# Reordering the last stage of a two-layer transformer kernel: final normalisation first, first net layer as two accumulated products

### Which function is being tuned?

```python
xn = _layernorm(x)
x = x + L0_attn(xn) + L0_ffn(xn)     # 16 heads, causal; the long part
xn = _layernorm(x)                   # the second layer's norms
x = x + L1_attn(xn) + L1_ffn(xn)

def L1_ffn(x):
    gf = global_net(x.mean(over tokens))        # three small layers, one number
    out = x
    for _ in range(3):                          # cycles
        h = gelu(out @ w1 + b1); h = gelu(h @ w2 + b2); h = gelu(h @ w3 + b3)
        tf = sigmoid(h @ w4 + b4)
        coupling = 0.1 + adaptive_range * (0.7 * gf + 0.3 * tf - 0.5) * 2
        out = out + coupling * twist(out)       # twist swaps halves of the features, with signs
    return out
```

### What was edited?

`norm` of the last head no longer has `normalised(0)` ahead of it on VectorE; chunk 0 is normalised after the turn, chunks 1 and 2 after the statistics of chunk 3. TensorE makes all transposes of chunks 0 to 2 after the last output product. In cycles 1 and 2 of the net the first layer is the sum of two products with the same weights, accumulated in its bank: one with the base `S0`, one with the product `TH`. The sum of both comes behind all four products on VectorE; the next base waits for the first layer that read the old one.

```diff
 def layer_1(n):
                     pe.wait_ge(x1t_copied, n + 1)
                     pe.wait_ge(*((normed, H * NCH - 1), (normed, H * NCH), (acc_ready, PAIRS * NCH - 1),
                                  (acc_ready, PAIRS * NCH))[c])
-                else:
-                    pe.wait_ge(*moved(n // NCH - 1, c))
-                pe.matmul(NB[c], mat(CW1), (XNT if n < NCH else COS)[:, cs], start=True, stop=True).then_inc(layer1, 1)
+                    pe.matmul(NB[c], mat(CW1), XNT[:, cs], start=True, stop=True).then_inc(layer1, 1)
+                    return
+                done = n - NCH + 1
+                pe.wait_ge(th_ready, done)
+                pe.wait_ge(s0_ready, done)
+                pe.matmul(NB[c], mat(CW1), S0[:, c, :], start=True, stop=False)
+                pe.wait_ge(prod_ready, done)
+                pe.matmul(NB[c], mat(CW1), TH[:, c, :], start=False, stop=True).then_inc(layer1, 1)
...
 def ends(w):                                   # TensorE
-                if w == FIRST_TRANSPOSES:
+                if w == TOTAL + OUT_LAG - 1:
                     transposed(0)
                     transposed(1)
-                if w == TOTAL + OUT_LAG - 1:
                     transposed(2)
                     layer_1(0)
                     layer_1(1)
...
 def slot(w):                                   # VectorE
-                if w == TOTAL:
-                    normalised(1)
                 first, second = WORKS[w]
                 works(first)
...
-                if w == TOTAL - 1:
+                if w == FIRST_TRANSPOSES:
                     reciprocals(0, 12)
                     normalised(0)
-                if w == FIRST_TRANSPOSES:
-                    normalised(2)
-                    token_sum(0)
                 for kind, c, e, _ in first:
                     if kind == "out" and e == H - 1:
                         stats(c)
+                if w == TOTAL + OUT_LAG - 1:
+                    normalised(1)
+                    normalised(2)
+                    token_sum(0)
...
 def base(cyc, c):
                 if cyc:
                     v.wait_ge(*moved(cyc - 1, c))
+                    v.wait_ge(layer1, cyc * NCH + c + 1)
...
 def product(cyc, c):
-                return v.scalar_tensor_tensor(out=TH[:, c, :], in0=TH[:, c, :], scalar=TC[:, 1:2], in1=TW[:, cs],
-                                              op0=ALU.mult, op1=ALU.mult)
-            def step(cyc, c):
-                link(product(cyc, c))
+                v.scalar_tensor_tensor(out=TH[:, c, :], in0=TH[:, c, :], scalar=TC[:, 1:2], in1=TW[:, cs],
+                                       op0=ALU.mult, op1=ALU.mult).then_inc(prod_ready, 1)
+            def add(cyc, c):
+                v.wait_ge(prod_ready, cyc * NCH + c + 1)
                 v.wait_ge(s0_ready, cyc * NCH + c + 1)
                 v.tensor_tensor(COS[:, c * CH:(c + 1) * CH], S0[:, c, :], TH[:, c, :], ALU.add).then_inc(cn_out, 1)
             base(0, 0)
             base(0, 1)
-            step(0, 0)
-            step(0, 1)
+            product(0, 0)
+            product(0, 1)
             for c in (2, 3):
                 base(0, c)
-                step(0, c)
+                product(0, c)
+            for c in range(NCH):
+                add(0, c)
...
             for c in range(NCH):
-                step(1, c)
+                product(1, c)
+            for c in range(NCH):
+                add(1, c)
...
 def slot(w):                                   # ScalarE
                 if w == FIRST_TRANSPOSES:
-                    for c in range(NCH - 1):
-                        x1_copy(c)
+                    x1_copy(0)
                     x1_standard(12, NT, NCH)
+                    x1_copy(1)
+                    x1_copy(2)
```

More of the change, by code:

```diff
@@ L322, in build @@
         h1_ready, h2_ready, h3_ready, th_ready = sem("h1_ready"), sem("h2_ready"), sem("h3_ready"), sem("th_ready")
-        s0_ready, biased = sem("s0_ready"), sem("biased")
+        s0_ready, prod_ready, biased = sem("s0_ready"), sem("prod_ready"), sem("biased")
         swapped_in, cn_out = [sem(f"swapped_in{c}") for c in range(NCH)], sem("cn_out")
@@ L729, in plus @@
             def plus(part, c):
-                pe.wait_ge(*((s0_ready, (CYCLES - 1) * NCH + c + 1) if part is S0 else moved(CYCLES - 1, c)))
+                pe.wait_ge(s0_ready if part is S0 else prod_ready, (CYCLES - 1) * NCH + c + 1)
                 for t in range(4):
@@ L1350, in _ @@
             for c in range(NCH):
-                product(2, c).then_inc(cn_out, 1)
+                product(2, c)
             v.wait_ge(biased, NCH)
```

### Where does the old version spend its time?

How to read it: one execution, slowest core, us unless ns; L and a number is a source line. 1 busy time by engine, 2 the same in 40 slices (tenths; PEclk the granted TensorE clock), 3 DMA queues, 4 the chain that set the end, 5 groups by cost and what they waited for, 6 DMA issues and landing times.

```text
span 780.3 us, 24617 instructions
## 1 busy us (share of the span) xinstructions
PE 734.4 (94%) x9822; PEld 490.9 (63%) x9822; DVE 644.5 (83%) x1557; ACT 499.6 (64%) x914; POOL 613.8 (79%) x519
## 2 busy tenths in 40 slices
PE   4779988999999999999999999999999999999777
PEld 2335655766676666666776677666766677767434
DVE  7888788888989898888888898889898977683584
ACT  6755656466666676666656666766667666667554
POOL 1256989599988998799979998899989998989000
PEclk9889999999999999999999999999999999999999
DMA  9260122402042021412240204112330222000224
GB/s 265 63 158 29 36 77 55 103 36 69 30 105 61 29 83 48 105 42 70 56 110 30 69 30 114 52 42 71 78 88 30 82 62 64 3 2 3 55 59 103
DMA packets 34770, 52.00 MB, mean 67 GB/s; under 512 B 7264, under 2 KB 13024, under 8 KB 34656
## 3 DMA queue, kind: packets, MB, share of 16 engines
q1 hardware_dynamic: 34656, 50.43, 24.3%
HBM read 6.30 MB, written 1.05 MB: 9 GB/s over the span
## 4 chain that ended last, share of the span: by engine, by line
PE 77%; DVE 15%; ACT 3%; issue 3%; SPq 1%; DMA 1%; ACTq 0%; DVEq 0%
PE WK L602 13%; PE ST L624 13%; PE ST L625 13%; PE OO L644 7%; PE OO L642 7%; PE OO L646 7%; DVE MP L1109 4%; DVE WK L1105 2%; PE WK L654 2%; PE ST L628 2%; PE WK L611 1%; PE WK L590 1%; PE WK L591 1%; PE WK L592 1%; PE WK L678 1%
## 5 line engine op out<-in xcount | busy, mean ns | idle before, releaser
L1436 ACT ACTIVATE PR<-ST,SX 128x512 f32<-128x512 f32 (+3 forms) x640 | 382.8, 622 | 203.8 <-PE ST L625 123.0
L1625 POOL TENSOR_TENSOR PL<-PR 128x1024 f16<-128x1024 f32 x192 | 361.1, 1898 | 58.9 <-ACT PR L1436 57.6
L1109 DVE TENSOR_REDUCE MP<-WK 128x1 f32<-128x512 f32 x384 | 261.1, 686 | 63.7 <-PE WK L602 62.2
L642 PE MATMUL OO<-LS,PR 128*128 128x65 f16 x2176 | 231.6, 193 | 0.4 <-POOL PL L1630 0.2
L644 PE MATMUL OO<-LS,PR 128*128 128x64 f16 x2176 | 231.1, 193 | 0.0
L646 PE MATMUL OO<-LS,PL 128*128 128x65 f16 x2176 | 230.6, 192 | 0.0
L602 PE MATMUL WK<-KK,QS 128*128 128x512 f16 (+3 forms) x640 | 222.2, 349 | 5.1 <-DVE MP L1109 3.3
L624 PE MATMUL ST<-QS,KK 128*128 128x512 f16 (+3 forms) x640 | 222.9, 348 | 1.7 <-ACT PR L1436 1.5
L625 PE MATMUL ST<-QM,KL 65*128 65x512 f16 (+3 forms) x640 | 224.2, 351 | 0.0
L642 PEld LDWEIGHTS OO<-LS,PR 128*128 128x128 bf16 x2176 | 202.2, 97 | 28.1 <-POOL PL L1630 0.6
L644 PEld LDWEIGHTS OO<-LS,PR 128*128 128x128 bf16 x2176 | 200.7, 97 | 23.4 <-issue 0.6
(11 more groups left out here) (260 smaller groups left out, 808.4 us busy)
## 6 DMA issues: line engine op xcount, KB each, us to landing
RSW<-RA SPq DMA_DIRECT2D x112, 128.0 KB, 2.0
KK<-SG SPq DMA_DIRECT2D x62, 128.0 KB, 2.3
QS<-SG SPq DMA_DIRECT2D x60, 128.0 KB, 2.3
QM<-SG SPq DMA_DIRECT2D x30, 128.0 KB, 2.4
KL<-SG SPq DMA_DIRECT2D x30, 128.0 KB, 2.3
SG<-COS SPq DMA_DIRECT2D x16, 128.0 KB, 2.3
X<-x SPq DMA_DIRECT2D x4, 256.0 KB, 3.8
COS<-cosT SPq DMA_DIRECT2D x2, 512.0 KB, 6.2
```

The lines of the kernel that those rows point to most:

```text
L642: pe.matmul(o, PH[:, b, j, ts], LS[:, k0 + j, 0:L + 1], start=(k0 + j + t == 0), stop=False, skip_group_check=True)
L1109: v.tensor_reduce(best, WK[:, bank_of(n), 0:w], AX.X, ALU.max).then_inc(piece_done, 1)
L1436: act.activation(PR[:, g % PBUF, j, n0:CH], ST[:, scores_bank(g, j), n0:CH], ACT.Exp, scale=SX[:, min(g // (2 * UNITS), 1):min(g // (2 * U ...
L1625: pool.tensor_tensor(PL[:, b, :, :], PR[:, b, :, :], PH[:, b, :, :], ALU.subtract).then_inc(low_probs, 2)
```

### How fast was the old version?

| what | value |
|---|---|
| device time, median of 3 runs | 782.74 us (782.66 to 782.99) |
| profiled execution | 782.08 us, its span 780.3 us |
| busy: TensorE, VectorE, ScalarE, GpSimd | 94%, 83%, 64%, 79% of the span |
| stretch 720 to 730 us: TensorE, VectorE, ScalarE busy | 7.77, 7.19, 4.46 us of 10 |
| stretch 730 to 740 us: the same; granted clock | 8.16, 3.99, 6.36 us; 0.83 |
| stretch 740 to 750 us: the same; granted clock | 6.55, 8.68, 5.32 us; 1.00 |
| stretch 750 to 760 us: the same; granted clock | 9.19, 7.42, 5.17 us; 1.00 |
| stretch 760 to 770 us: the same; granted clock | 9.74, 6.12, 4.81 us; 1.00 |

### What was predicted before the run?

The last 55 us were taken as a chain of single steps, engines waiting for each other, set by when the last chunk reaches each step. 2.6 - 1.2 + 2.0 = 3.4 us lost gave 786.0 us, range 783.9 to 788.2.

### What happened to the run time?

Run time went up by 0.65%.

The changed kernel takes 786.95 us (median of 8 runs, 785.81 to 788.56), the kernel before 782.45 us (8 runs, 778.82 to 783.21). The ratio is 1.0065, 95% interval 1.0049 to 1.0081: slower by 5.1 us (3.8 to 6.3). The profiled execution took 785.82 us, its span is 784.0 us, 3.7 us more than the span before.

What follows compares the result with a forecast made beforehand.

Steps and rivals of the forecast that it cites:

- The front: Last turn to third layer of cycle 0: 2.6 us lost, as work on chunks 0 to 2 now precedes chunk 3.
- the quotient's earlier start: In the front, the last quotient no longer queues behind four normalisations: 0.5 us of TensorE's 1.23 us wait goes.
- normalisation 3: In the front on VectorE, behind normalisations 1 and 2 and the first token sum: put at 733.1 us instead of 730.93.
- The first layer of chunk 3: In the front on TensorE: ends near 737.3 us instead of 735.05, so 2.2 us lost.
- half clock: In the front, two of TensorE's first-layer products at half clock cost 1.7 us more.
- The second layer: In the front, cycle 0's second layer then runs warm and returns 1 to 1.5 us.
- the clock kept: Strongest way to end not slower: TensorE keeps full clock through the front, leaving 1.0 us lost there.
- Cycle 1: VectorE's sums leave the path, TensorE does eight products instead of four: to 750.1 instead of 751.2 us, 1.2 us gained.
- 1.2 us earlier at best: Cycle 2's start, after the residual that ended at 758.85 us, comes earlier by at most cycle 1's gain.
- Cycle 2: Nine products take 7.7 us, to 765.4 instead of 764.5 us: 2.0 us lost against cycle 1's gain.

### Why was the prediction right in its sum, and where a step was not?

The front below is the stretch from the last turn (TensorE's transposition of the last quotient) to the net's third layer in cycle 0; the net part is the first layer as two products, with its later sums.

**The main cause** of the slower time is where VectorE normalises chunks 1 and 2: behind the last statistics instead of ahead of them. TensorE then cannot do its work on these chunks while the last chunk is still being summed. With the front part of the change alone the kernel took 784.36 us where the kernel before took 781.37 (ratio 1.0047, 1.0031 to 1.0063); with the same front, the final quotient still first, but chunks 0 to 2 normalised in VectorE's waits ahead of the last statistics, it took 781.62 (ratio 1.0004, 0.9987 to 1.002). Chunk 0 moved with them, and its share was not measured apart. The net part of the change alone took 781.6 us (ratio 1.0008, 0.9993 to 1.0023).

**The front** was predicted to lose 2.6 us, because work on chunks 0 to 2 that ran in TensorE's waits would now stand ahead of chunk 3. The trace of the change has 2.2 (16.64 instead of 14.29 us from the last turn to the net's third layer, less 0.1 for an earlier turn). The pieces: the quotient's earlier start was put at 0.5 us, TensorE's wait for it fell by 0.4; normalisation 3 was put at 733.1 us and started at 732.84. The first layer of chunk 3 was put at an end of 737.3 us at full clock, with 1.7 us more if two products ran at half clock; the second layer, which follows it, started at 738.44. Of the 3.5 us that the stretch to the second layer is longer, 2.5 are the order: with the front part alone and TensorE kept at full clock by extra products the stretch still took 12.82 us against 10.33, and the kernel 783.8 us (ratio 1.0031, 1.0017 to 1.0046). The other 1.0 is half clock, less than the 1.7 allowed for. The second layer then ran at full clock and returned 1.2 us, within the 1 to 1.5 predicted. With the clock kept, the prediction left 1.0 us lost in the front; that trace has 1.3 (15.63 instead of 14.29 us to the third layer).

**The clock**, then, is not the main cause, but it moves between pieces. The granted clock stands at 0.50 (1.2 of 2.4 GHz) from 728 to 734 us after the change, when TensorE had had gaps since 723.8; before the change it was 0.50 from 734 to 736 and 0.65 from 736 to 738, behind a gap of its own. These are the stretches of before and then of after, columns: stretch, length, busy us of TensorE, weight loads, VectorE, ScalarE, GpSimd, granted clock, DMA share, GB/s.

```profile
732.00:734.00 2.00, 1.16 (x6) 0.72 (x6) 1.79 (x4) 1.80 (x4) 0.00 (x0) 1.00 0.00 0
734.00:736.00 2.00, 2.00 (x6) 0.42 (x5) 0.57 (x4) 1.26 (x2) 0.00 (x0) 0.50 0.57 131
736.00:738.00 2.00, 2.00 (x10) 0.56 (x6) 0.00 (x0) 0.83 (x2) 0.00 (x0) 0.65 0.00 0
```

```profile
724.00:726.00 2.00, 0.63 (x4) 0.44 (x5) 0.53 (x2) 0.60 (x1) 0.00 (x0) 1.00 0.00 0
...
728.00:730.00 2.00, 1.05 (x4) 0.64 (x4) 1.93 (x10) 0.71 (x2) 0.00 (x0) 0.50 0.00 0
...
732.00:734.00 2.00, 2.00 (x7) 1.48 (x7) 1.93 (x9) 1.50 (x3) 0.00 (x0) 0.50 0.17 41
734.00:736.00 2.00, 2.00 (x5) 0.74 (x5) 1.15 (x2) 1.67 (x2) 0.00 (x0) 0.98 0.87 202
```

The Trainium skill, page "TensorE: Matmul & The Clock Gate", section "What's actually happening", says that "the default state is throttled, and activity releases the throttle"; the trace agrees, in that 0.50 follows gaps and 0.98 comes back from 734 to 736 us, in and behind solid work (2.00 us busy of 2 from 732 on).

**Cycle 1** was predicted to gain 1.2 us by feeding base and product to TensorE separately, and up to its second layer it gained 1.1 (11.1 us from the third layer of cycle 0 instead of 12.2). The prediction took this gain into cycle 2 as an earlier start ("1.2 us earlier at best"). **That step failed.** The sums, which feed the swapping DMAs, now come behind all products, 0.6 us apart. The swaps of the four chunks, two transfers of 128 KB each, still land 1.2 to 1.3 us apart (bases at 752.93, 754.23, 755.57 and 756.81 us, VectorE idle ahead of each until its DMA). VectorE's last base waits for the last swap, the four bias additions (2.49 us together) queue behind it, and VectorE's first product of cycle 1 starts at 759.88 us, 2.2 us later than before (757.71), just what the front had lost: of the 1.1 us nothing is left.

```profile
756.81 0.75 DVE L1320 SCALAR_TENSOR_TENSOR XN<-SG,TC,COS 128x512 f32<-128x512 f32 x1 [0.49 <-DMA SG<-COS]
757.48 2.49 DVE L1351 TENSOR_TENSOR ACC<-ACC,RW 128x512 f32<-128x512 f32 x4
759.88 2.74 DVE L1329 SCALAR_TENSOR_TENSOR PL<-PL,TC,SG 128x512 f32<-128x512 f32 x4
```

With the accumulation in cycle 1 alone and the front of before the kernel took 781.83 us (ratio 1.0008, 0.9996 to 1.002), no less than before; with the bias additions also moved ahead of those bases it took 779.5 (ratio 0.9974, 0.9959 to 0.9989) against 781.37. That the two halves of a swap share their time fits the Trainium skill, page "DMA: Bandwidth & Descriptors", section "Rules for kernel authors", which says that two transfers to disjoint halves of the partitions serialize. Here the transfers follow each other 0.61 to 0.65 us apart on SyncE's queue, two to a chunk, while the DMA engines are 86 to 94% busy; whether the queue or the engines set this pace no run here separates.

**Cycle 2** was predicted to cost 2.0 us, that is cycle 1's gain and 0.8 us more; it cost 2.6. TensorE's ten products in a row are as predicted, 0.86 us each behind the first: from VectorE's first product of cycle 1 to cycle 2's second layer it takes 8.39 us (759.88 to 768.27) instead of 6.82 (757.71 to 764.53). The 0.6 us beyond the prediction come from the residual, the TensorE product that carries the biased sum of the layers before into the output and so waits for the late bias additions. So the net part was put at 0.8 us lost and cost 1.5 in the traces, and the front's smaller loss, 2.2 instead of 2.6, hid part of it: 3.4 us were forecast in sum, the profile shows 3.7. That two misses of opposite sign brought the sum so close is luck. The timed runs split the loss otherwise, 3.7 us (2.4 to 4.9) for the front part alone and 0.6 (-0.5 to 1.8) for the net part alone, so they decide neither between 2.2 and 2.6 nor between 0.8 and 1.5; that the gain of cycle 1 does not reach cycle 2 they do show, by the run with the accumulation in cycle 1 alone.

The forecast was 786.0 us within 783.9 to 788.2, and 786.95 was measured. The timed loss, 5.1 us (3.8 to 6.3), is larger than both the forecast 3.4 and the 3.7 of the traced execution, which took 785.82 us and was one of the two shortest of eight. With the front part alone, executions with a mean granted clock of 0.975 and 0.984 took 787.57 and 782.65 us, so the clock may make the rest; no trace of a long execution shows where, and it stays open.

### What carries over to other kernels?

Work on parts that are ready early belongs into the waits of the part that is late: moving it behind the late part to start one step of that part 0.4 us sooner put another engine's work on the path, and made the stretch to the net's second layer 2.5 us longer at full clock. When a chain becomes shorter on one engine, follow its result to every consumer: here the sum was no longer needed by TensorE, but it still started the swaps, and an instruction queued behind the swaps' consumer gave the whole gain back. Doubling TensorE's products paid here only in the cycle in which TensorE waited anyway (cycle 1, 1.1 us), and cost time in the cycle in which it had ten products to do in a row.

### What did the runs show that was not expected?

Keeping TensorE busy in the front with extra products did not do away with half clock: in that execution it came in cycle 1, where it is in no other trace of this case, and cost 1.6 us there (38.84 instead of 37.19 us for the cycles). And with the accumulation in cycle 1, which alone gained nothing (781.83 us), four bias additions moved ahead of the next bases made a kernel 1.9 us faster than before (779.5 against 781.37; 1.0 us in the traces from the third layer on, the rest unexplained). The bias additions moved without that accumulation were not tried; in the kernel before they end at 756.41 us, 1.3 us ahead of the first product of cycle 1, which waits for the tanh, so its trace gives no reason for a gain.
